# Second pair's operands scaled by ScalarE block by block, last sums split between engines, filler matmuls on TensorE

**Profiler page.** The page is one execution under the profiler, slowest core; times in us unless marked ns, Lnnn a source line. Parts: engine busy times, 40 slices in busy tenths (PEclk is TensorE's granted clock), DMA queues, the critical chain, the costliest instruction groups (busy, mean ns, idle before and its releaser), DMA issues.

```text
span 838.1 us, 13758 instructions
## 1 busy us (share of the span) xinstructions
PE 807.9 (96%) x4690; PEld 417.1 (50%) x4690; DVE 698.2 (83%) x1006; ACT 443.6 (53%) x590; POOL 243.7 (29%) x233
## 2 busy tenths in 40 slices
PE   2999999889999999999999999999999999999997
PEld 1444574434555555555555555555555555555553
DVE  7999787988888888888888888888888888888885
ACT  3999668945444444444444444444444444444440
POOL 3777660002222222222222222222222222222220
PEclk9999999899999999999999999999999999999999
DMA  8999930002222222222222222222222222222312
GB/s 344 420 420 420 427 127 1 0 26 102 101 101 101 101 101 100 100 100 100 100 100 100 100 100 100 100 100 100 100 100 100 100 100 100 100 100 100 100 51 100
DMA packets 28920, 109.95 MB, mean 131 GB/s; under 512 B 2904, under 2 KB 3040, under 8 KB 27872
## 3 DMA queue, kind: packets, MB, share of 16 engines
q1 hardware_dynamic: 28608, 109.59, 34.9%
q10 hardware_dynamic: 288, 0.07, 0.0%
HBM read 76.09 MB, written 33.56 MB: 131 GB/s over the span
## 4 chain that ended last, share of the span: by engine, by line
PE 87%; issue 8%; DVE 1%; DMA 1%; ACT 1%; POOL 1%; SPq 0%; POOLq 0%; DVEq 0%
PE ps L1221 66%; PE ps L1089 10%; PE ps L1201 3%; PE ps L1203 3%; PE ps L1202 3%; PE ps L1151 1%; DMA x_most<-in_x_dram 1%; POOL h_lo L487 0%; ACT adj_t L607 0%; DVE result L996 0%; DVE adj L822 0%; PE ps L1123 0%; PE ps L1145 0%; DVE result L986 0%; DVE halves L740 0%
## 5 line engine op out<-in xcount | busy, mean ns | idle before, releaser
L1221 PE MATMUL ps<-right,left 128*128 128x512 f16 x2688 | 592.7, 380 | 4.7 <-ACT left L583 2.0
L1221 PEld LDWEIGHTS ps<-right,left 128*128 128x128 f16 x2688 | 260.3, 98 | 310.3 <-issue 2.9
L487 POOL TENSOR_TENSOR h_lo<-h,h_hi 128x1024 f16<-128x1024 f32 x62 | 165.6, 2671 | 518.2 <-ACT h_hi L560 518.2
L583 ACT CAST left<-z 128x512 f16<-128x512 f32 x217 | 125.7, 617 | 189.7 <-DVE z L951 109.1
L971 DVE TENSOR_TENSOR left<-z,left 128x512 f16<-128x512 f32 x217 | 143.3, 683 | 21.6 <-ACT left L583 21.6
L996 DVE SCALAR_TENSOR_TENSOR result<-result,bias_sb,x 128x1024 f32<-128x1024 f32 (+1 forms) x65 | 138.0, 2124 | 0.1
L556 ACT ACTIVATE h<-x,norms 128x1024 f32<-128x1024 f32 x62 | 76.9, 1240 | 95.1 <-POOL h_lo L487 95.1
L1201 PE MATMUL ps<-w_hi,h_hi 128*128 128x128 f16 x496 | 87.2, 220 | 2.2 <-DVE degree L893 2.0
L1203 PE MATMUL ps<-w_hi,h_lo 128*128 128x128 f16 x496 | 87.3, 220 | 0.0
L1202 PE MATMUL ps<-w_lo,h_hi 128*128 128x128 f16 x496 | 87.2, 220 | 0.0
L1089 PE MATMUL ps<-x_most,ident 128*128 128x512 f32 x168 | 75.8, 613 | 9.0 <-ACT x_most L518 9.0
(11 more groups left out here) (148 smaller groups left out, 586.0 us busy)
## 6 DMA issues: line engine op xcount, KB each, us to landing
x<-in_x_dram SPq DMA_DIRECT2D x64, 512.0 KB, 3.9
out_dram<-result SPq DMA_DIRECT2D x63, 512.0 KB, 2.9
x_most<-in_x_dram SPq DMA_DIRECT2D x27, 1024.0 KB, 18.3
x_most<-in_L_gnn_gumbel_dram SPq DMA_DIRECT2D x8, 1024.0 KB, 20.9
x_end<-in_x_dram SPq DMA_DIRECT2D x4, 1024.0 KB, 18.8
x_most<-in_x_dram SPq DMA_DIRECT2D x2, 512.0 KB, 4.7
dinv_row<-dinv_dram SPq DMA_DIRECT2D x1, 512.0 KB, 3.7
out_dram<-result SPq DMA_DIRECT2D x2, 256.0 KB, 2.3
```

Source lines behind the costliest of these rows:

```text
L487: pool.tensor_tensor(h_lo[:, parity], h[:], h_hi[:, parity], ALU.subtract).then_inc(h_lo_ready, 1)
L583: act.copy(left[:, parity, k, 0], z[:, of]).then_inc(left_hi_ready, 1)
L1221: mm = pe.matmul(bank(BANK[k]), left[:, parity, k, left_part, i * P:i * P + P], right[:, right_half, i, RIGHT[k]], start=(k in OPENS and n ...
```

**Old kernel.**

| what | value |
|---|---|
| time, median of 3 runs | 839.84 us (839.72 to 840.96) |
| the profiled execution's own time | 839.96 us |
| its span in the profile | 838.1 us |
| TensorE matmul busy | 807.9 us (96%) |
| VectorE busy | 698.2 us (83%) |
| ScalarE busy | 443.6 us (53%) |
| GpSimd busy | 243.7 us (29%) |
| matmuls of the seven products (L1221) | 592.7 us, 2688 |
| one steady pair, from 200.0 us | 20.6 us |

**Reference program.**

```python
h = relu(layernorm(x))                       # x is (64, 128, 1024) f32, over the last axis
x_avg = h.mean over the 64 batches, as (1024, 128); x_norm = x_avg / max(|x_avg|, 1e-12)
sim = (x_norm @ x_norm.T + 1) * 0.5
adj = sim + gumbel[:, 0] > 1 - sim + gumbel[:, 1]          # (1024, 1024)
adj_sym = clip(adj + adj.T, 0, 1); nmask = clip(adj_sym + eye, 0, 1)
common = nmask @ nmask.T
W = adj * where(adj_sym * (common > 1) > 0, common / common.max() * common, 0)
deg = W.sum(axis=0); dinv = where(deg > 0, deg ** -0.5, 0)
Wn = dinv[:, None] * W * dinv[None, :]
out = x + (Wn applied over the nodes to (h @ weight)) + bias   # weight is the input adj, (128, 128)
```

**Patch.**

- The weight is loaded on SyncE's queue ahead of x, and the first batch comes in two halves with a semaphore each.
- In the group before the last, TensorE sums one half row less and VectorE adds that half to share; each half of the total waits for its own half of TensorE's sum.
- The first pair's A12 block is scaled by ScalarE (four operations), not VectorE, and the kept second batch's scaling is placed differently among the conversions.
- The second pair's z blocks are scaled by ScalarE in 128-column operations (scale_next), not by VectorE's scale_y; VectorE's and TensorE's waits follow.
- TensorE runs 68 filler matmuls (keep_busy) between the last steps of the degrees, and projects batch 2 whole and half of batch 3 ahead of them.
- TensorE's loop over pairs is written out in full.

```diff
@@ -338,6 +341,12 @@
...
+        NEXT_PLACE = {A11: (0, 0), A12: (0, 1), A21: (1, 0), A22: (1, 1)}
+
+        def next_blocks(of):
+
+            return KS * ((A11, A21, A12, A22).index(of) + 1)
+
         def done_count(p, k, order=STEADY):
@@ -358,7 +367,9 @@
...
-            load_x1(0, 0, 1, x_first_in)
+            sp.dma_start(w_in[:], weight).then_inc(weight_in, 16)
+            for n, half in enumerate(HALVES):
+                sp.dma_start(x1(0)[:, 0, half], x_btn[:, batches_of(0) * G, half]).then_inc(x_first_in[n], 16)
             load_x1(0, 1, 1, x1_in[0][0])
@@ -386,7 +397,8 @@
...
             sp.wait_ge(dinv_t_ready, 1)
-            sp.wait_ge(first_z_ready[0], 2)
+            sp.wait_ge(z_a11_ready, 1)
+            sp.wait_ge(z_a12_ready, KS)
             for e in range(2):
@@ -475,7 +487,7 @@
...
-            pool.wait_ge(share_summed, GROUPS + 1)
+            pool.wait_ge(share_summed, GROUPS + 2)
             for pair in range(2):
@@ -502,7 +514,6 @@
...
-            act.dma_start(w_in[:], weight).then_inc(weight_in, 16)
             act.dma_start(bias_sb[:], bias_col).then_inc(bias_in, 16)
@@ -562,17 +573,34 @@
...
+            def scale_next(of, blocks):
+
+                e, m = NEXT_PLACE[of]
+                act.wait_ge(y_done, 3 + e)
+                act.wait_ge(dinv_y_ready, 1)
+                if of == A22:
+                    act.wait_ge(left_lo_ready, NUM)
+                else:
+                    act.wait_ge(s_ready, 4 if of == A12 else 3)
+                for c in blocks:
+                    act.activation(z[:, of, c * P:c * P + P], y_bank(e)[:, (m * KS + c) * P:(m * KS + c + 1) * P],
+                                          ACT.Copy, scale=dinv_y[:, m * KS + c:m * KS + c + 1]).then_inc(z_next_ready, 1)
+
             def high_left(p, k, parity):
...
                     act.wait_ge(s_ready, p * 4 + (SUM_ORDER.index(of) + 1))
+                elif p is 1:
+                    act.wait_ge(z_next_ready, next_blocks(of))
                 elif p is not 0:
-                    act.wait_ge(y_ready, (p - 1) * 2 + (2 if of == A22 else 1))
+                    act.wait_ge(y_ready, (p - 2) * 2 + (2 if of == A22 else 1))
                 elif of == A22:
-                    act.wait_ge(first_z_ready[1], S)
+                    act.wait_ge(z_second_ready, S)
+                elif of == A12:
+                    act.wait_ge(z_a12_ready, KS)
                 else:
-                    act.wait_ge(first_z_ready[0], 1 if of == A11 else 2)
+                    act.wait_ge(z_a11_ready, 1)
                 if not isinstance(p, int) or p >= 2:
@@ -646,36 +674,43 @@
...
-            def second_z(blocks):
-                act.wait_ge(dinv_ready, 1)
-                act.wait_ge(first_y_ready, 2)
+            def scale_first(b, blocks, ready):
                 for c in blocks:
-                    act.activation(z[:, A21 + c // KS, c % KS * P:c % KS * P + P], first_y[1][:, c * P:c * P + P],
-                                   ACT.Copy, scale=dinv[:, c:c + 1]).then_inc(first_z_ready[1], 1)
-
+                    act.activation(z[:, ((A11, A12), (A21, A22))[b][c // KS], c % KS * P:c % KS * P + P],
+                                   first_y[b][:, c * P:c * P + P], ACT.Copy, scale=dinv[:, c:c + 1]).then_inc(ready, 1)
+
+            act.wait_ge(dinv_ready, 1)
+            act.wait_ge(first_y_ready, 2)
             high_left(0, P1, 0)
+            scale_first(0, range(KS, S), z_a12_ready)
+            high_left(0, P2, 0)
             act.wait_ge(dinv_turned, 1)
             act.copy(dinv_t[0:S], ps[0:S, 1, P:2 * P]).then_inc(dinv_t_ready, 1)
-            second_z(range(0, KS))
-            high_left(0, P2, 0)
+            scale_first(1, range(0, 2), z_second_ready)
             seed_b(0, FIRST)
-            second_z(range(KS, S))
+            scale_first(1, range(2, S), z_second_ready)
             high_left(0, P7, 0)
...
             high_left(0, P6, 0)
+            scale_next(A11, range(KS))
             act.wait_ge(dinv_spread, 16)
...
             act.activation(dinv_row[:], dinv_row[:], ACT.Copy, scale=unscale[:, 0:1]).then_inc(dinv_row_ready, 1)
+            scale_next(A21, range(0, 1))
             keep_u2(0, FIRST)
...
             high_left(0, P4, 0)
+            high_left(1, P1, 1)
+            scale_next(A21, range(1, KS))
             keep_u4(0, FIRST)
+            scale_next(A12, range(KS))
+            high_left(1, P2, 1)
+            scale_next(A22, range(KS))
...
-            high_next(0, HI_ORDER[:2], 1)
             high_next(0, HI_ORDER[2:], 1)
@@ -734,12 +769,14 @@
...
                     if g == 0 and q == 0:
-                        dve.wait_ge(x_first_in, 16)
+                        dve.wait_ge(x_first_in[0], 16)
                     elif g == 0 and q == 1 or q % 2 == 0:
...
                         invert(g - 1)
+                    if g == 0 and q == 0:
+                        dve.wait_ge(x_first_in[1], 16)
                     if q:
@@ -778,14 +815,17 @@
...
                                   ALU.mult, ALU.add).then_inc(h_last, 1)
+            dve.wait_ge(h1_ready, B - G)
+            dve.wait_ge(share_summed, last)
+            dve.tensor_tensor(share[:, H:N], share[:, H:N], x1(last - 1)[:, G - 1, H:N], ALU.add).then_inc(share_summed, 1)
             for n, q in enumerate((2, 3)):
                 dve.wait_ge(h_last, n + 1)
-                dve.wait_ge(share_summed, last + n)
+                dve.wait_ge(share_summed, GROUPS + n)
                 dve.scalar_tensor_tensor(out=share[:], in0=x1(last)[:, q], scalar=0.0, in1=share[:],
                                          op0=ALU.max, op1=ALU.add).then_inc(share_summed, 1)
-            dve.wait_ge(share_summed, GROUPS + 1)
-            dve.wait_ge(sum_done, 1)
-            for half in HALVES:
+            dve.wait_ge(share_summed, GROUPS + 2)
+            for n, half in enumerate(HALVES):
+                dve.wait_ge(sum_done, n + 1)
                 dve.tensor_tensor(total[:, half], ps[:, SUM, half], share[:, half], ALU.add).then_inc(total_ready, 1)
@@ -912,13 +952,8 @@
...
-            def first_z(m):
-                blocks = slice(m * KS, m * KS + KS)
-                dve.tensor_tensor(rows(z[:, (A11, A12)[m]]), rows(first_y[0][:, m * H:m * H + H]),
-                                  dinv[:, blocks].unsqueeze(2).to_broadcast([P, KS, P]),
-                                  ALU.mult).then_inc(first_z_ready[0], 1)
-
-            first_z(0)
+            dve.tensor_tensor(rows(z[:, A11]), rows(first_y[0][:, 0:H]), dinv[:, 0:KS].unsqueeze(2).to_broadcast([P, KS, P]),
+                              ALU.mult).then_inc(z_a11_ready, 1)
             dve.wait_ge(live_spread, 1)
@@ -944,14 +979,18 @@
...
                     if p is 0:
-                        dve.wait_ge(first_z_ready[0], 2)
-                        dve.wait_ge(first_z_ready[1], KS)
+                        dve.wait_ge(z_a12_ready, KS)
+                        dve.wait_ge(z_second_ready, KS)
+                    elif p is 1:
+                        dve.wait_ge(z_next_ready, next_blocks(A21))
                     else:
-                        dve.wait_ge(y_ready, (p - 1) * 2 + 2)
+                        dve.wait_ge(y_ready, (p - 2) * 2 + 2)
                     dve.tensor_tensor(z[:, S3], z[:, A11], z[:, A21], ALU.subtract).then_inc(s_ready, 1)
...
                     if p is 0:
-                        dve.wait_ge(first_z_ready[1], S)
+                        dve.wait_ge(z_second_ready, S)
+                    elif p is 1:
+                        dve.wait_ge(z_next_ready, next_blocks(A22))
                     dve.tensor_tensor(z[:, S1], z[:, A21], z[:, A22], ALU.add).then_inc(s_ready, 1)
@@ -999,7 +1038,6 @@
...
             low_left(0, P1, 0)
-            first_z(1)
             parts(S - 1, 0)
@@ -1024,20 +1062,25 @@
...
                 if more:
-                    scale_y(p * 2 + 2, 0)
+                    if p is not 0:
+                        scale_y(p * 2 + 2, 0)
                     low_left(p + 1, P1, parity)
...
                 scale_c(p, P2, BANK_B, 0, 0, c11_ready, order)
+                if p is 0:
+                    sum_c22(p, order)
+                    low_left(p + 1, P2, parity)
+                else:
+                    if more:
+                        low_left(p + 1, P2, parity)
+                    dve.wait_ge(result_stored[1], p * 16)
+                    sum_c22(p, order)
+                    if more:
+                        scale_y(p * 2 + 3, 1)
                 if more:
-                    low_left(p + 1, P2, parity)
-                if p is not 0:
-                    dve.wait_ge(result_stored[1], p * 16)
-                sum_c22(p, order)
-                if more:
-                    scale_y(p * 2 + 3, 1)
                     add_left(p + 1, S3)
@@ -1084,18 +1127,19 @@
...
-            def sum_element(g, q, stop=False):
-                for half in range(2):
```

(69 more changed lines are left out.)

**Outcome.** Change in run time: -0.44%.

The changed kernel takes 836.73 us (median of 7 runs, 836.18 to 837.04), the kernel before 839.84 us in the same comparison (median of 7, 838.14 to 841.73). The ratio is 0.9956, 95% interval 0.9944 to 0.9967: a gain of 3.1 us, where 4.9 us were forecast. The profiled execution took 836.71 us, its span is 834.9 us, for 838.1 us before: 3.2 us less.

What follows compares the result with a forecast made beforehand. Three short stretches were taken to bound the kernel: the normalisation stage's end, the clock, and the second pair's late first product. Their gains, 1.3 + 1.7 + 2.0 = 5.0 us, gave 834.9 us, range 833.0 to 837.8.

Steps and rivals of the forecast that it cites:

- the second pair: Second pair's first product, 2.04 us late: ScalarE scales early blocks in idle time and converts before the product is wanted; 2.0 us less.
- the wrong wait: Second pair's first product was said to wait for ScalarE's conversion, itself waiting 4.62 us for VectorE.
- The clock: From 164.2 to 169.9 us, granted clock 0.60: filler matmuls should hold the clock for the first product; 1.7 us less.
- the products behind would follow: Products after the first pair's first product follow its gain, as VectorE loses one scaling and ScalarE converts sooner; no separate size.
- the first term of the sum: End of the normalisation stage: half row to VectorE 0.9 us, first half of total not waiting 0.65 us; counted as 1.3 us.
- the start priced at 0: Kernel start: splitting the first load and moving the weight load were priced at 0.
- the case that only the clock still fell: Slower case in which only the clock still falls: 836.6 us; no chance of its own given.
- The way to the slower side: Written-out loop of 30 pairs: instructions from memory hold each pair up 0.25 us, 7.5 us in all, 842.4 us; given little.

**Why the prediction was right in its direction and 1.8 us too large.**

**The main cause of the 3.1 us gained** is the second pair. ScalarE now scales its four operand blocks, which takes two 1.22 us operations of VectorE off the queue ahead of the second pair's first product. In the trace of before that product began 2.04 us after TensorE had ended the first pair; now it follows without a gap, and 0.6 us more come back in the projection and the products behind it. With only this scaling given back to VectorE, the kernel took 839.55 us for 836.73, and TensorE was idle for 1.97 us at the same place. The prediction counted 2.0 us here, so the size was about right. It named the wrong wait, though: it put the idle time down to ScalarE's conversion, as the profile's row does. That row's two conversions are of later operands; the last to come is VectorE's scaling of the first pair's third result, which empties the bank. In the kernel before it ends at 190.02 us and the product begins at 190.15; in the run with the scaling given back these are 189.35 and 189.41. The same queue of VectorE stands behind both, so the remedy worked; that the size came out with the wrong wait was in part luck.

**The clock.** The prediction had the filler matmuls hold the clock in the stretch of the degrees, for 1.7 us. They did: the granted clock is 1.00 where it was 0.50 to 0.60 (its two levels are 2.4 and 1.2 GHz), the first product takes 2.75 us for 4.38, and with the chain to it 0.52 us shorter that is 2.1 us. Without the fillers the kernel took 838.77 us, and the clock fell again after TensorE had idled 2.53 us. The Trainium skill, TensorE: Matmul & The Clock Gate, section "What's actually happening", has a gate that sets the rate by how busy the array has been. The traces agree in this stretch: 1.00 where fillers kept TensorE busy for 7.63 of the 8 us from 160 us on, 0.50 to 0.53 in the run without them. Near 109 us, below, they do not show it. The prediction also said that the products behind would follow. They did so only in part: 0.57 us of the lead at the second product were gone by the fifth. ScalarE's six block scalings of the kept second batch (169.28 to 171.14 us) now stand ahead of the third product's operand, and the chain behind it made the fourth product wait 0.55 us.

**The step that failed** is the first term of the sum, 1.3 us off the kernel for the end of the first stage, or rather what was put at nothing beside it. The count of the new division of the sums was right as far as it went: from VectorE's third batch to the total there were 89.28 us for 90.63, which is 1.35 us. But the start priced at 0 took 0.46 us of it, so at the total 0.89 us were left, and at the first weights row it was a loss of 1.00 us. Three things made it so.

- The new start, priced at 0, delayed the third load: VectorE took its third batch at 10.29 us for 9.83. VectorE, which waits for no load after that, carried the delay to the total. With the old start put back the total came 0.56 us earlier and the kernel took 836.16 us for 836.73, a difference that the intervals do not part.
- The prediction ended its account at the total and took it that the next stage would just move. In the trace of the changed kernel TensorE's clock, which had stayed up there before, was at its lower level from about 109 to 112.5 us. That put the first transposed block 1.73 us further from the total, nearly all of the 1.89 us by which the stage grew (32.34 us for 30.45). With the old division of the sums, and so GpSimd's work as early against the total as before, the fallen clock alone made it 32.06 us.
- GpSimd's noise (its arithmetic on the gumbel input) waits for VectorE's last addition, and with one operation more and the later start that came at 99.61 us for 98.36. Its low half of batch 3's h, which it makes behind the noise, thereby moved beside VectorE's masks. In the changed kernel this cost little, since the slow clock had put the masks later too (a mask took 0.95 us for 0.68). With the clock held by 13 more fillers, and the h placed later, the mask took 2.66 us beside it and the stage 33.19 us. By an estimate from the rows, GpSimd's later work alone, with the clock up, would put the end of the first mask near 22.2 us after the total, where it is with the fallen clock too, so the clock's 1.7 us could not simply be had back. The one run of the changed kernel with a mean clock of 1.000 fits this: it took 837.04 us, no less than the others.

With only the old division of the last sums put back, the kernel took 836.91 us, the same as with the new, but for two reasons that cancel: where the clock fell it took 837.39 to 838.39 us, and in four of the eight runs it stayed up, with 835.72 to 836.43. Taken together, the changed kernel has 0.9 - 1.9 = -1.0 us at the first weights row, 0.5 + 1.6 us to the second product, -0.6 us to the fifth, 2.0 + 0.6 us in the second pair: 3.2 us, the difference of the spans. The prediction gave 836.6 us for the case that only the clock still fell; that the time came out next to it is chance, as the clock held in the stretch that was meant and fell in another.

**The way to the slower side**, instructions of the written-out loop coming too slowly, did not occur: the queue that brings instructions moved 0.62 MB for 0.20, and the blocks of a steady pair begin 20.81 us apart in both kernels.

What stays open is why the clock falls near 109 us. It fell there or a little later in the traces of the changed kernel and of five variants of it, and not in the trace of before, though TensorE did the same matmuls ahead of it in nearly the same time (8.74 us from the total to the similarity's first matmul, before 8.60), and was busy for 7.60 of the 8 us from 100 us on, before 7.53. It also differs from run to run: a mean clock of 1.000, so no such fall, was seen in one of the seven runs of the changed kernel, in six of ten with the second pair's scaling given back, and in four of eight with the old division of the sums. The 13 fillers in the waits there went with a clock of 1.00 until 124 us, in one trace. Fillers alone, without the moved h, were not tried.

**What to carry to other kernels.**

A gain at the end of one stage has to be followed to the next point where all engines meet: an operation given to an idle engine also delays whatever a third engine waits for there, and where it lands next can matter more than what it saved. When a profile names the releaser of an idle time, look up which operand that row made, and which other wait of the instruction ended just before its start. Filler matmuls across a wait pay where a product on the chain follows directly; holding the clock in one place does not keep it up in the next.

**What the runs showed of the hardware.**

VectorE and GpSimd stop each other, and not by a small share. Two additions of VectorE with both inputs in SBUF (share, f32) took 4.28 us when GpSimd's noise began 0.02 us ahead of the second of them, and 2.56 without it; a bf16 maximum (nmask) of 0.68 us took 2.66 us beside GpSimd's subtraction of 2.14 us, which began 0.03 us ahead of it. The Trainium skill, SBUF — State Buffer, section "Who interferes with whom", says that a VectorE instruction with two SBUF inputs contends with a GpSimd one that reads SBUF, that the port pair which they share is an exclusive lock, and that the order of issue decides who is blocked. These traces agree: 0.68 + 2.14 = 2.82 us is about the 2.66 us seen. It would also be a reason for the old wait, which held the noise back until VectorE's additions were done.

The spread narrowed. The seven runs of the changed kernel lie within 0.9 us, the seven of before beside them within 3.6 us, and its 27 in the first session of experiments within 5.5 us (838.12 to 843.61), the slower of them at a lower mean clock (843.61 us at 0.990, 838.12 us at 0.999). The stretch without fillers is where the clock fell in the trace of before, and with the fillers left out of the changed kernel its ten runs lay within 2.4 us, at mean clocks of 0.993 to 0.998.
